# Moving a chunk's sums by destination from tiles 11–19 to tiles 8–16 in a two-layer graph kernel, with the pieces around them re-placed

## What was changed

The sums by `dst` begin at TensorE's tile 8 instead of 11, and end at tile 16 instead of 19 (three a tile). The pieces of `spread` are placed so that each comes at least eight tiles behind the tile of TensorE that frees it: the later two of the first six at VectorE's tiles 19, 20 and 23, 24, and the last four (`LATE_AT`, in the next chunk) at tiles 3, 4, 8 and 9. `attr_left` moves from tile 24, where it directly followed `window`, to tile 1 of the next stage, and `attr_parts` from tile 1 to tile 3. `slope` stays at tile 22. Each gather of GpSimd waits for a tile of its own, where five gathers shared one wait before.

```diff
-        SUM_AT, ROWS_AT = 11, 0
+        SUM_AT, ROWS_AT = 8, 0
         FIVES = J // 5
         EARLY = 3
-        LATE_AT = {2: 1, 3: 1, 8: 2}
-        PIECES = {0: ["x_of_dst"], 1: ["x_in", "attr_parts", "rel2", "dst_hot"], 2: ["dst_hot"], 3: ["dst_hot"], 4: ["dst_hot"], 5: ["dst_hot", "diff"],
+        LATE_AT = {3: 1, 4: 1, 8: 1, 9: 1}
+        PIECES = {0: ["x_of_dst"], 1: ["x_in", "attr_left", "rel2", "dst_hot"], 2: ["dst_hot"], 3: ["dst_hot", "attr_parts"], 4: ["dst_hot"], 5: ["dst_hot", "diff"],
                   6: ["pay", "lo"], 7: ["scale"], 9: ["scaled"], 10: ["left"], 11: ["parts"], 12: ["dst_rel"],
-                  14: ["spread"], 15: ["spread"], 17: ["spread"], 18: ["spread"], 21: ["spread"], 22: ["spread", "slope"], 24: ["window", "attr_left"]}
+                  14: ["spread"], 15: ["spread"], 19: ["spread"], 20: ["spread"], 22: ["slope"], 23: ["spread"], 24: ["spread", "window"]}
...
-                    if pace is not None and j % GROUP == 0:
+                    if pace is not None:
                         pool.wait_ge(hi_hot_free, pace + j)
                         pool.sem_inc(gather_begun, 1)
-                    if first is not None and j % GROUP == 0 and first[j // GROUP] is not None:
-                        pool.wait_ge(*first[j // GROUP])
+                    if first is not None and first[j] is not None:
+                        pool.wait_ge(*first[j])
                         pool.sem_inc(gather_begun, 1)
...
+                if piece == "attr_left":
+                    dve.wait_ge(attr0_ready, n + 1)
+                    v.tensor_tensor(left[:, :, F + 1:2 * F + 1], a16[:, b, :].rearrange("p (j f) -> p j f", f=F),
+                                    parts[:, :, 0, F + 1:2 * F + 1], ALU.subtract).then_inc(attr_left_ready, 1)
...
-                if piece == "attr_left":
-                    dve.wait_ge(attr0_ready, m + 1)
-                    v.tensor_tensor(left[:, :, F + 1:2 * F + 1], a16[:, b, :].rearrange("p (j f) -> p j f", f=F),
-                                    parts[:, :, 0, F + 1:2 * F + 1], ALU.subtract).then_inc(attr_left_ready, 1)
```

More of the change, by code:

```diff
@@ L283, in gnn_kernel @@
         TROW, TCOL = TAIL // P, TAIL % P
-        SUM_AT, ROWS_AT = 11, 0
+        SUM_AT, ROWS_AT = 8, 0
         FIVES = J // 5
         EARLY = 3
-        LATE_AT = {2: 1, 3: 1, 8: 2}
-        PIECES = {0: ["x_of_dst"], 1: ["x_in", "attr_parts", "rel2", "dst_hot"], 2: ["dst_hot"], 3: ["dst_hot"], 4: ["dst_hot"], 5: ["dst_hot", "diff"],
+        LATE_AT = {3: 1, 4: 1, 8: 1, 9: 1}
+        PIECES = {0: ["x_of_dst"], 1: ["x_in", "attr_left", "rel2", "dst_hot"], 2: ["dst_hot"], 3: ["dst_hot", "attr_parts"], 4: ["dst_hot"], 5: ["dst_hot", "diff"],
                   6: ["pay", "lo"], 7: ["scale"], 9: ["scaled"], 10: ["left"], 11: ["parts"], 12: ["dst_rel"],
-                  14: ["spread"], 15: ["spread"], 17: ["spread"], 18: ["spread"], 21: ["spread"], 22: ["spread", "slope"], 24: ["window", "attr_left"]}
[L299 to L302, removed]
+                  14: ["spread"], 15: ["spread"], 19: ["spread"], 20: ["spread"], 22: ["slope"], 23: ["spread"], 24: ["spread", "window"]}
+        FIRST_PIECES = {0: ["dst_rel", "slope"]}
+        SECOND_PIECES = {0: ["rel2"] + ["dst_hot"] * 5 + ["attr_left", "attr_parts", "dst_rel", "x_of_dst", "x_in", "lo", "diff", "pay", "scale", "scaled", "left", "parts", "slope"] +
+                            ["spread"] * 6 + ["window"]}
+        FIRST_HALF = ["dst_rel", "slope"]
         A_STEPS, B_STEPS = 2, 20
@@ L428, in gather @@
                         bass.IndirectOffsetOnAxis(ap=src_i[:, b, j:j + 1], axis=0)).then_inc(gathered[b], 16)
-            AHEAD, GROUP = 10, 5
+            AHEAD = 10
             gather(0, 0)
-            gather(0, 1, first=[None, (pay_ready, 1), (parts_ready, 1), (spread_ready, 1), (hi_hot_free, LEAD + 1)])
-            gather(1, 0, first=[(hi_hot_free, LEAD + 4 * t) for t in range(1, 6)])
+            gather(0, 1, first=[[None, (pay_ready, 1), (part0_ready, 1), (parts_ready, 1), (spread_ready, 1)][j // 5] if j % 5 == 0 and j else None for j in range(J)])
+            gather(1, 0, first=[(hi_hot_free, LEAD + 1 + j * 4 // 5) for j in range(J)])
             with pool.Fori(0, (C - 3) // 2) as i:
```

## The computation

```python
dx = jnp.maximum(edge_attr_2[:, 0], 1e-6); inv_dx = 1.0 / dx
slope = edge_attr_2[:, 1] * inv_dx
diff = (x[dst] - x[src]) * inv_dx[:, None]
d1 = segment_sum(diff, dst, N) - segment_sum(diff, src, N)
S = segment_sum(slope, dst, N)                       # the same for all 16 features
u = x - clip(dt, 0.01, 2.0) * (x * d1 + g * S)
x = layernorm(x + u)
mean = segment_sum(edge_attr_16, dst, N) / maximum(segment_sum(1, dst, N), 1)
return layernorm(x + mean)
```

## The kernel as it stood

| | before |
|---|---|
| time, median of 3 runs | 4892.78 us |
| the profiled execution: its own time | 4878.77 us |
| its span in the profile | 4876.9 us |
| TensorE matmuls busy (share of the span) | 4540.5 us (93%) |
| VectorE busy | 3863.9 us (79%) |
| GpSimd busy | 3415.5 us (70%) |
| ScalarE busy | 1458.3 us (30%) |
| mean granted TensorE clock | 0.978 |

### Its profile

The page is one execution under the profiler, slowest core; times in us unless marked ns, Lnnn a source line. Parts: engine busy times, 40 slices in busy tenths (PEclk is TensorE's granted clock), DMA queues, the critical chain, the costliest instruction groups (busy, mean ns, idle before and its releaser), DMA issues. The chain is left out here.

```text
span 4876.9 us, 73841 instructions
## 1 busy us (share of the span) xinstructions
PE 4540.5 (93%) x31379; PEld 1241.3 (25%) x12630; DVE 3863.9 (79%) x8600; ACT 1458.3 (30%) x1018; POOL 3415.5 (70%) x3133
## 2 busy tenths in 40 slices
PE   4899999999999999999999999999999999999997
PEld 1222222222222222222222222222222222222222
DVE  6677877787778787788788787878777878788877
ACT  4222332233322233223322332223332233222321
POOL 6676777777767777767777777777777777777760
PEclk9899999999999999999999999999999999999998
DMA  3111111111111111111111111111111111111110
GB/s 87 31 33 32 32 39 35 32 32 32 39 34 32 32 33 40 32 32 32 39 34 32 32 38 34 34 32 32 33 40 32 32 32 39 32 34 32 32 30 7
DMA packets 210291, 167.80 MB, mean 34 GB/s; under 512 B 124650, under 2 KB 193774, under 8 KB 210024
## 3 DMA queue, kind: packets, MB, share of 16 engines
q1 hardware_dynamic: 109798, 139.79, 9.3%
q0 software_dynamic: 100000, 25.80, 6.1%
q10 hardware_dynamic: 476, 2.01, 0.1%
HBM read 164.55 MB, written 2.81 MB: 34 GB/s over the span
## 5 line engine op out<-in xcount | busy, mean ns | idle before, releaser
L426 POOL DMA_INDIRECT x_src<-in_x_dram,src_i x3125 | 3410.5, 1091 | 1334.4 <-issue 889.7
L655 PE MATMUL ps_src<-hi_hot,spread_lo 128*128 128x392 bf16 x18750 | 4192.3, 332 | 39.3 <-issue 38.6
L650 PE MATMUL ps_src<-hi_hot,spread_lo 128*128 128x392 bf16 x6250 | 2070.9, 331 | 174.7 <-issue 79.7
L976 DVE TENSOR_SCALAR hi_hot<-col_h,hi_f,scale 128x1568 bf16<-128x1568 f16 x3125 | 2126.6, 696 | 101.8 <-PE ps_src L655 66.9
L650 PEld LDWEIGHTS ps_src<-hi_hot,spread_lo 128*128 128x128 f16 x6250 | 620.6, 99 | 1216.2 <-issue 883.6
L951 DVE TENSOR_TENSOR spread_lo<-spread_lo,halves 128x640 f16<-128x640 f16 x1250 | 595.5, 484 | 76.8 <-PE ps_src L655 41.3
L592 PEld LDWEIGHTS ps_x<-xwin,nodes_mem 112*128 112x128 bf16 x3125 | 306.6, 99 | 1347.5 <-issue 1337.6
L603 PEld LDWEIGHTS ps_w<-dst_hots,parts 128*102 128x102 bf16 x3125 | 392.3, 127 | 1000.4 <-issue 961.2
L592 PE MATMUL ps_x<-xwin,nodes_mem 112*128 112x48 bf16 x3125 | 586.0, 190 | 48.6 <-issue 28.3
L499 ACT CAST parts<-pay 128x425 bf16<-128x425 f32 x125 | 72.4, 579 | 1490.3 <-DVE pay L867 1418.8
L603 PE MATMUL ps_w<-dst_hots,parts 128*102 128x112 bf16 x3125 | 501.2, 213 | 12.4 <-issue 12.3
(11 more groups left out here) (114 smaller groups left out, 1137.7 us busy)
## 6 DMA issues: line engine op xcount, KB each, us to landing
rel_all<-rel_d SPq DMA_DIRECT2D x125, 800.0 KB
x_src<-in_x_dram,src_i POOLq DMA_INDIRECT x3125
a<-in_edge_attr_dram SPq DMA_DIRECT2D x125, 200.0 KB
a<-in_edge_attr_dram SPq DMA_DIRECT2D x125, 25.0 KB
src_i<-in_src_dram SPq DMA_DIRECT2D x125, 12.5 KB
dst_i<-in_dst_dram SPq DMA_DIRECT2D x125, 12.5 KB
xwin<-xparts_d SPq DMA_DIRECT2D x125, 10.5 KB
dst_sum<-in_dst_dram SPq DMA_DIRECT2D x1, 1400.0 KB
```

The lines of the kernel that those rows point to most:

```text
L426: nc.gpsimd.indirect_dma_start(x_src[:, b, j * F:(j + 1) * F], None, x[:, :], bass.IndirectOffsetOnAxis(ap=src_i[:, b, j:j + 1], axis=0)). ...
L650: return nc.tensor.matmul(out_bank, weights, moving, start=False, stop=stop)
L655: return nc.tensor.add_instruction(mybir.InstMatmult(name=nc.get_next_instruction_name(), engine=pe.engine, start_tensor_calc=False, stop_ ...
L976: v.tensor_scalar(hi_hot[:, slot(j), :], col_h[:, :], hi_f[:, b, j:j + 1], scale[:, b, j:j + 1], ALU.is_equal, ALU.mult).then_inc(hi_hot_r ...
```

## Measured

The kernel now needs 2.3% more time.

| | before | changed |
|---|---|---|
| time, median | 4887.8 us (8 runs, 4882.24 to 4897.7) | 5003.61 us (8 runs, 4996.24 to 5008.44) |
| ratio to before | 1 | 1.0234, 95% interval 1.0223 to 1.0245 |
| span of the profiled execution | 4876.9 us | 4989.9 us |
| TensorE / VectorE / GpSimd busy | 4540.5 / 3863.9 / 3415.5 us | 4548.6 / 3898.7 / 3382.1 us |
| mean granted TensorE clock | 0.978 | 0.987 |

What follows compares the result with a forecast made beforehand. TensorE was taken to bound the kernel, busy 477.85 of a steady 500 us. A net gain of some 1.25 us a chunk, 125 × 1.25 = 156 us, from 4892.8 us gave about 4735 us, range 4640 to 4870 us.

Steps and rivals of the forecast that it cites:

- VectorE starts only 4 us ahead of TensorE: At a chunk's start: VectorE begins one-hots 4 us before TensorE reaches that chunk, so TensorE pauses in the first ten tiles.
- The change ends those pauses in tiles 0 to 4: At a chunk's start: sums ending at tile 16 should remove TensorE's pauses, about 1.7 us for each of 125 chunks.
- the 1.7 us that were forecast: TensorE's idle time for each of the 125 chunks, from 22.15 us in a steady 500 us; said to be removable.
- The window and the next one-hots come 2 to 4 us earlier: On VectorE at a chunk's end: sums end three tiles or about 4 us sooner, bringing both forward 2 to 4 us.
- The other loop, window to `parts` to first sum: Not loosened: VectorE needs 20.8 us, about 22.5 us remain; some chunks stall at tile 8 by perhaps half a microsecond.
- The forecast rival: Window to parts usually takes VectorE over 24 us; TensorE waits two microseconds at tile 8; about 4930 us; slower: chance 0.15.
- The spread's waits and the single gathers cost only engines with room: Spread's new waits on VectorE and one wait per gather on GpSimd cost engines with room; no loss was given for them.

## Looking back

### Why the prediction was wrong

The main cause of the loss: the kernel's gathers make TensorE's counts of finished tiles reach VectorE late (in the place shown up to 7 us after a tile has ended; 0.01 us without gathers) and make TensorE pause, and the change puts more of VectorE's waits for these counts ahead of its `window` piece, which stands in a loop: last sum by `dst` on TensorE, `window` (which adds that sum up) and then `parts` (the next sums' payload) on VectorE, next first sum on TensorE. With the gathers left out both kernels take the same time to 0.2%, 4521.7 us with the change and 4513.9 us without it, and TensorE pauses in neither. With the gathers, the window starts 4.27 us after the last sum instead of 0.83 us. `parts` is then so late that in 86 of 115 chunks the first sum follows it at the least distance there is (in none before), and TensorE waits at the tile of the first sum: 2.26 us for a tile that can be done in 1.43 us (before: 1.44 us). These 0.83 us are nearly the whole loss of 0.93 us a chunk.

Point by point:

- **VectorE starts only 4 us ahead of TensorE, with its heaviest pieces next, and so TensorE pauses in the first ten tiles.** This is the step that failed. The pauses were real, but the narrow start does not make them: with the gathers left out and VectorE's order untouched, the kernel before ran 500 us without one idle moment of TensorE, though VectorE's first one-hot came only 5.37 us ahead of TensorE's tile there, as against 5.21 us with the gathers (means of 115 chunks). And in the 85 of 115 chunks in which the window came in time (within 0.3 us of the last sum), the next tiles 0 to 4 still took 8.85 us, where they take 6.88 us without gathers. Some of the pauses did run through VectorE: 62.2 us of TensorE's idle time in the kernel before, 0.5 us a chunk, ended with a one-hot of VectorE's. But they too need the gathers. A pause whose end is put down to "issue", beside an engine that also happens to be late, does not say that this engine caused it.
- **The change ends those pauses in tiles 0 to 4.** Right: these tiles went from 9.29 to 6.96 us a chunk, more than the 1.7 us that were forecast. But other pauses came in their place: tile 5 grew from 1.40 to 2.71 us, tile 8 from 1.53 to 2.26 us and tile 17 from 1.50 to 2.29 us.
- **The window and the next one-hots come 2 to 4 us earlier.** Right without the gathers (4.0 and 3.7 us, measured against TensorE's next tile 0). In the kernel as it runs it is 1.2 us for the window and 2.0 us for the one-hots. The window was taken to follow the sum as soon as the sum is done. The leg from sum to window was left out of the account, and it is the one that grew, by 3.44 us; without gathers it is 0.13 us in both kernels.
- **The other loop, window to `parts` to first sum, might stall by half a microsecond at tile 8.** The loop was the right one, and the stall is 0.83 us. VectorE's part was forecast at 20.8 us from one chunk of the kernel before, where the mean is 22.17 us; that the changed kernel has 21.07 us is partly luck. The forecast rival was slower by a wait at tile 8, because this part takes over 24 us. The wait came, but not in that way: the same loop closed through the leg ahead of it, from last sum to window.
- **The spread's waits and the single gathers cost only engines with room.** Wrong for `spread`, which was put at nothing: VectorE has over 3 us to spare in a chunk, but two halves now stand right ahead of the window, and the first of them waits for TensorE's count. With `spread` alone put back to its old tiles the ratio to the kernel before was 1.0042, where the whole change has 1.0234. A wait for each gather, put alone into the kernel before, cost 0.56%.

How much each part costs by itself stays open, since they do not add up: sums at tile 8 with `attr_left` moved lose 1.0% alone; that with spread moved as well 1.9%; all of it 2.3%; and all but the earlier sums 2.9% (each against the kernel before of its own series). What within a gather holds TensorE's counts back (the issue on GpSimd, its descriptors, its traffic or its completion counts) was not tried: the runs without gathers leave out all of it at once. They show that the gathers are needed for the pauses, and not by what. Loading of instructions by DMA does not account for them: the instruction queues moved 17 packets in the whole run of the kernel before, and 17 in its run without gathers.

### What to carry to other kernels

When the busiest engine pauses where nothing in its program waits, take the suspected traffic out in one run before any order is tuned around the pauses: here that run was 9% faster and showed that the two orders are equal without it. For an order with a loop through two engines, list every leg, the delivery of the count among them; work that waits on another engine's progress should not stand right ahead of the piece that closes the loop. GpSimd's gathers were better paced by the counter of the engine that they disturb (5003.6 us) than by VectorE's (5465.6 us) or by one wait for 25 of them (6663.8 us); that this is because they give way when it is late was not tested.

### What the runs showed of the hardware that was not expected

- With 25 indirect gathers of 128 rows issued back to back (1.25 us apart), TensorE came down to one matmul in 1.4 us, with the DMA engines busy 0.11 of the time and a mean granted clock of 0.60 in that stretch (1.2 GHz for most of it, TensorE having stood); the kernel took 6663.8 us, the kernel before 4882.8 us beside it.
- TensorE's counter of finished tiles is raised 0.01 us after a tile's end without gathers; with the change and the gathers the trace has no such moment from 2026.61 to 2033.70, while five tiles ended, and then five within 0.4 us.
- Pacing the same gathers by VectorE's counter in place of TensorE's made the changed kernel 5465.6 us, 11.9% over the kernel before; the kernel with TensorE's counter is 2.3% over it.
- The load of 800 KB a chunk did not pause TensorE: in the kernel before without gathers it reached 397 GB/s at a DMA share of 0.98 over a microsecond, and TensorE was busy all through that microsecond.
